# Moving three small Hadamard products and one normaliser inside an attention and feed-forward kernel

### Which function is being tuned?

```python
x = hidden                                     # (4, 512, 512) f32
sa, ca, ga, sb, cb, gb = (silu(c) @ wmod) split in 6; |ga|, |gb| at least 0.25
h = layernorm(x) * (1 + ca) + sa
q, k, v = h @ W.T + bias, 16 heads of 32
qp, kp = elu(q) + 1, elu(k) + 1
attn = (qp @ (kp.T @ v)) / (qp @ sum(kp) + 1e-6)
x = x + ga * (attn @ o_w.T + o_b)
h = layernorm(x) * (1 + cb) + sb
hidden = fwht(silu(h @ W1.T) * (h @ W3.T))     # Walsh-Hadamard over 2048
x = x + gb * (hidden @ W2.T)
```

### What was edited?

Batch b >= 1 multiplies its first chunk behind key tile 3 instead of 0, its second behind query tile 1 instead of in the value tiles, and its third behind output tile 3 instead of in front of the output tiles. The transposes, splits, evacuations, loads and stores move with them on VectorE, ScalarE and the DMA queue. The normaliser of batch 0, its epsilon and its reciprocal move from the start of batch 1 to batch 0, in front of the transposes of batch 1's input. The tables of buffer use are reordered to match (left out here).

```diff
--- before
+++ after
...
@@ -473,6 +473,7 @@
             sp.dma_start(g_dram, gr[:, :, :]).then_inc(st_g, 16)
             for b in range(NB):
                 if b >= 1:
+                    load_chunk(chunk_at(b, 1))
                     store_chunk(chunk_at(b, 0))
                 if b >= 2:
                     load_ga(b)
@@ -492,15 +493,11 @@
                     sp.wait_ge(kv_full, KT * NB)
                     for i in range(2):
                         sp.dma_start(x1res[i][:, :, :], x1_of(i)).then_inc(ld_x1[i], 16)
-                if 1 <= b < NB - 1:
-                    load_chunk(chunk_at(b + 1, 0))
-                    store_chunk(chunk_at(b, 2))
                 if b + 1 < NB:
                     sp.wait_ge(tr_full, tr_at[("h", b + 1, KT - 1)] + 1)
                 if b + 2 < NB:
                     load_xa(b + 2)
                 if b == 0:
-                    load_chunk(chunk_at(1, 1))
                     sp.wait_ge(wmx_used, 4)
                     sp.wait_ge(col_ps, 1)
                     sp.wait_ge(st_g, 16)
@@ -511,9 +508,10 @@
                         store_x1(b - 1, t)
                     if t >= 1:
                         load_xt(b, t - 1)
-                    if t == 2 and 1 <= b < NB - 1:
-                        load_chunk(chunk_at(b + 1, 1))
                 load_xt(b, TT - 1)
+                if 1 <= b < NB - 1:
+                    load_chunk(chunk_at(b + 1, 0))
+                    store_chunk(chunk_at(b, 2))
             sp.wait_ge(xob_ready, NB * TT)
             sp.dma_start(gb_bc[:, :, :], g_dram[:, 1, :].partition_broadcast(P)).then_inc(ld_gb, 16)
             sp.wait_ge(pj_full, len(pj_at))
@@ -716,11 +714,11 @@
                 key_weight(kt)
 
             for b in range(NB):
-                if b >= 1:
+                if b >= 2:
                     normaliser(b - 1)
                 for t in range(TT):
                     project_tile("k", b, t)
-                    if t == 0 and b >= 1:
+                    if t == 3 and b >= 1:
                         hadamard(chunk_at(b, 0))
                     if t == 1 and b == 1:
                         pe.wait_ge(ld_wmx, 48)
@@ -737,8 +735,6 @@
                     attend(b - 1, 0)
                 for t in range(TT):
                     project_tile("v", b, t)
-                    if t == 2 and b >= 1:
-                        hadamard(chunk_at(b, 1))
                     if t < TT - 1 and b >= 1:
                         attend(b - 1, t + 1)
                     if b == 0 and t == 1:
@@ -751,14 +747,18 @@
                     pe.wait_ge(had_step, 14)
                 for t in range(2):
                     project_tile("q", b, t)
+                if b >= 1:
+                    hadamard(chunk_at(b, 1))
                 key_values(b)
                 for t in range(2, TT):
                     project_tile("q", b, t)
-                if b >= 1 and chunk_at(b, 2) is not None:
-                    hadamard(chunk_at(b, 2))
-                for t in range(TT):
+                for t in range(TT):
+                    if b == 0 and t == 0:
+                        normaliser(0)
                     if b >= 1:
                         project_tile("o", b - 1, t)
+                    if t == TT - 1 and b >= 1 and chunk_at(b, 2) is not None:
+                        hadamard(chunk_at(b, 2))
                     if transposed_after(b, t):
                         if b + 1 < NB:
                             transposes("h", b + 1, xa, transposed_after(b, t))
@@ -945,7 +945,9 @@
             act.wait_ge(mod_ready, 2)
             modulate("h", 0)
             for b in range(NB):
-                if b >= 1:
+                if b >= 2:
+                    if chunk_at(b - 1, 2) is not None:
+                        chunk_out(chunk_at(b - 1, 2))
                     normaliser_epsilon(b - 1)
                 for t in range(TT):
                     if t == 1 and b >= 1:
@@ -958,8 +960,8 @@
                     feature_exp(("k", b, t))
                     if b == 0:
                         weight_to_hi(VW, t)
-                    if t == 0 and b >= 1:
-                        chunk_out(chunk_at(b, 0))
+                    if t == 2 and b >= 1:
+                        chunk_to_hi(chunk_at(b, 0))
                     if t >= 1:
                         to_hi(("k", b, t - 1))
                 if b >= 1:
@@ -969,8 +971,8 @@
                         to_hi(("a", b - 1, t))
                     if t == 0:
                         to_hi(("k", b, TT - 1))
-                    if t == 1 and b >= 1:
-                        chunk_to_hi(chunk_at(b, 1))
+                    if t == 0 and b >= 1:
+                        chunk_out(chunk_at(b, 0))
                     if b == 0 and t == 2:
                         act.wait_ge(wmx_used, 1)
                         mod_to_rows(zb, 0)
@@ -980,20 +982,20 @@
                     if b == 0:
                         for kt in range(2 * t, min(2 * t + 2, KT)):
                             weight_to_hi(QW, kt)
+                for t in range(TT):
                     if t == 2 and b >= 1:
                         chunk_out(chunk_at(b, 1))
-                for t in range(TT):
                     feature_exp(("q", b, t))
+                    if t == 0 and b >= 1:
+                        chunk_to_hi(chunk_at(b, 1))
                     if t >= 1:
                         to_hi(("q", b, t - 1))
-                    if t == 2 and b >= 1 and chunk_at(b, 2) is not None:
-                        chunk_to_hi(chunk_at(b, 2))
                     if t == 2:
                         act.wait_ge(st_ready, KT * (b + 1))
                         nc.scalar.activation(st_hi[:, :], st32[:, :], ACT.Copy).then_inc(st_hi_done, 1)
                 to_hi(("q", b, TT - 1))
-                if b >= 1 and chunk_at(b, 2) is not None:
-                    chunk_out(chunk_at(b, 2))
+                if b == 0:
+                    normaliser_epsilon(0)
                 if b + 1 < NB:
                     modulate("h", b + 1, range(2))
                     if b == 0:
@@ -1003,7 +1005,8 @@
                     if b == 0:
                         for kt in range(KT):
                             weight_to_hi(OW, kt)
-                    chunk_to_hi(chunk_at(b + 1, 0))
+                    if b >= 1:
+                        chunk_to_hi(chunk_at(b, 2))
             act.wait_ge(mod_ready, 4)
             modulate("h2", 0, range(2))
             normaliser_epsilon(NB - 1)
@@ -1289,13 +1292,13 @@
                         modulation(3, ab[:, KT * NB:], 1.0)
                     if b >= 1 and t == 1:
                         inverse_lo(b - 1)
+                        chunk_transpose(chunk_at(b, 0))
                 if b == 0:
                     weight_to_lo(VW, TT - 1)
                 else:
+                    chunk_to_lo(chunk_at(b, 0))
                     attention(b - 1, 0)
                 feature(("k", b, TT - 1))
-                if b >= 1:
-                    chunk_transpose(chunk_at(b, 1))
                 for t in range(TT):
                     value_lo(b, t)
                     if b == 0:
@@ -1304,8 +1307,8 @@
                     else:
                         if t < TT - 1:
                             attention(b - 1, t + 1)
-                    if t == 1 and b >= 1:
-                        chunk_to_lo(chunk_at(b, 1))
+                    if t == 3 and b >= 1:
+                        chunk_transpose(chunk_at(b, 1))
                     if t == 3 and b == 0:
                         dve.wait_ge(g_ps, 1)
                         gate(0, kv_bank[0][0:NB, :], 0)
@@ -1317,22 +1320,24 @@
                     if t == 0:
                         statistics(n, ln_src)
                     if t == 1:
+                        if b >= 1:
+                            chunk_to_lo(chunk_at(b, 1))
                         mean_variance(n)
                     if t == 2:
-                        if b >= 1 and chunk_at(b, 2) is not None:
-                            chunk_transpose(chunk_at(b, 2))
                         key_value_state(b)
                         for u in range(TT):
                             normalise(n, u, ln_src, ln_src)
                     if t == 3:
                         dve.wait_ge(st_hi_done, b + 1)
                         nc.vector.tensor_tensor(st_lo[:, :], st32[:, :], st_hi[:, :].bitcast(F32), ALU.subtract).then_inc(st_split, 1)
-                        if b >= 1 and chunk_at(b, 2) is not None:
-                            chunk_to_lo(chunk_at(b, 2))
                 feature(("q", b, TT - 1))
                 if b == 1:
                     dve.wait_ge(st_g, 16)
-                for t in range(TT):
+                if b == 0:
+                    inverse(0)
+                for t in range(TT):
+                    if t == 1 and 1 <= b < NB - 1:
+                        chunk_transpose(chunk_at(b, 2))
                     if b == 0:
                         for kt in range(2 * t, min(2 * t + 2, KT)):
```

(17 more changed lines are left out.)

### What does the profiler show before the change?

The page is one execution under the profiler, slowest core; times in us unless marked ns, Lnnn a source line. Parts: engine busy times, 40 slices in busy tenths (PEclk is TensorE's granted clock), DMA queues, the critical chain, the costliest instruction groups (busy, mean ns, idle before and its releaser), DMA issues.

```text
span 860.6 us, 10704 instructions
## 1 busy us (share of the span) xinstructions
PE 812.6 (94%) x3609; PEld 649.4 (75%) x3609; DVE 421.9 (49%) x651; ACT 282.9 (33%) x453; POOL 372.5 (43%) x289
## 2 busy tenths in 40 slices
PE   6896998998999899999999999999999999999997
PEld 3773676776778578778888888888888888888885
DVE  4877455656667746534434334334434434443333
ACT  3546545455456334422212212122112112211111
POOL 4346224734745755655325424522532542442232
PEclk8999998999999999999999999999999999999999
DMA  8854411621454245111101101100200200000112
GB/s 238 179 134 151 119 50 49 195 62 50 139 123 142 97 155 129 23 39 24 26 25 23 27 26 19 30 24 10 39 11 18 44 0 24 0 0 1 49 53 94
DMA packets 134907, 56.86 MB, mean 66 GB/s; under 512 B 113484, under 2 KB 115536, under 8 KB 134872
## 3 DMA queue, kind: packets, MB, share of 16 engines
q1 hardware_dynamic: 134872, 56.42, 25.2%
HBM read 43.79 MB, written 12.60 MB: 66 GB/s over the span
## 4 chain that ended last, share of the span: by engine, by line
PE 81%; DVE 7%; ACT 4%; issue 3%; POOL 2%; DMA 2%; SPq 1%; POOLq 0%; DVEq 0%; ACTq 0%
PE bank L545 25%; PE bank L546 25%; PE bank L547 25%; PE bank L585 1%; PE bank L648 1%; DVE c_tr L1122 1%; DVE c_lo L1127 1%; DMA w_hadamard_scratch<-c_tr 1%; PE bank L676 1%; PE bank L661 1%; DMA wm<-in_L_wmod_dram 1%; ACT val L853 1%; DVE val L1149 1%; POOL h_lo L1477 1%; POOL f_lo L1461 1%
## 5 line engine op out<-in xcount | busy, mean ns | idle before, releaser
L378 POOL TENSOR_TENSOR x1res<-x1res,ot 128x512 f32<-128x512 f32 x126 | 163.1, 1295 | 204.4 <-DVE ot L1388 193.9
L545 PE MATMUL bank<-h_hi,f_hi 128*128 128x512 f32 x512 | 202.0, 395 | 2.1 <-POOL h_lo L1477 1.4
L547 PE MATMUL bank<-h_hi,f_lo 128*128 128x512 f32 x512 | 201.4, 393 | 0.0
L546 PE MATMUL bank<-h_lo,f_hi 128*128 128x512 f32 x512 | 201.4, 393 | 0.0
L1388 DVE TENSOR_TENSOR ot<-bank,gb_bc 128x512 f32<-128x512 f32 x128 | 87.9, 691 | 97.2 <-POOL x1res L378 59.9
L1402 DVE TENSOR_TENSOR hid<-bank,gate 128x512 f32<-128x512 f32 x64 | 44.2, 691 | 169.5 <-PE bank L547 166.0
L1030 ACT ACTIVATE gate<-bank 128x512 f32<-128x512 f32 x64 | 38.2, 597 | 235.8 <-PE bank L547 235.8
L545 PEld LDWEIGHTS bank<-h_hi,f_hi 128*128 128x128 f32 x512 | 96.5, 188 | 24.9 <-POOL h_lo L1477 2.2
L547 PEld LDWEIGHTS bank<-h_hi,f_lo 128*128 128x128 f32 x512 | 96.5, 189 | 21.8
L546 PEld LDWEIGHTS bank<-h_lo,f_hi 128*128 128x128 f32 x512 | 96.6, 189 | 21.6
L1035 ACT ACTIVATE hd_hi<-hid 128x512 fp32r<-128x512 f32 x64 | 40.5, 632 | 188.4 <-DVE hid L1402 188.4
(11 more groups left out here) (166 smaller groups left out, 1191.5 us busy)
## 6 DMA issues: line engine op xcount, KB each, us to landing
fraw<-in_L_ffn_W_dram SPq DMA_DIRECT2D x256, 32.0 KB, 1.9
wmx<-in_L_wmod_dram SPq DMA_DIRECT2D x4, 1024.0 KB, 5.1
c_raw<-in_L_ffn_W_dram SPq DMA_DIRECT2D x32, 128.0 KB, 2.9
xt<-_attn_hidden_states_dram SPq DMA_DIRECT2D x16, 256.0 KB, 2.9
w_hadamard_scratch<-c_tr SPq DMA_DIRECT2D x8, 512.0 KB, 4.2
x_scratch<-xt SPq DMA_DIRECT2D x16, 256.0 KB, 2.4
f2raw<-w_hadamard_scratch SPq DMA_DIRECT2D x8, 512.0 KB, 3.6
x1res<-x_scratch SPq DMA_DIRECT2D x4, 1024.0 KB, 7.4
```

Source lines behind the costliest of these rows:

```text
L378: eng.tensor_tensor(xr, xr, ot[:, t % 2, :], ALU.add).then_inc(added, 1)
L545: nc.tensor.matmul(o, l_hi, r_hi, start=first, stop=False)
L546: nc.tensor.matmul(o, l_hi, r_lo, start=False, stop=False)
L547: return nc.tensor.matmul(o, l_lo, r_hi, start=False, stop=last)
```

### What were the times without the change?

| | |
|---|---|
| median of 3 runs | 861.44 us |
| profiled execution | 862.31 us, span 860.6 us |
| TensorE busy | 812.6 us, 94% |
| VectorE, ScalarE, GpSimd busy | 421.9, 282.9, 372.5 us |
| mean granted clock of TensorE | 0.979 |
| chunk transpose on VectorE (c_tr), x8 | 1968 ns median |
| chunk store, issue to landing | 4.0 / 4.2 / 7.1 us |

### What did the forecast say?

TensorE bounds the first 260 us, its losses being waits: about 25 us of waits for 18.6, clock 5 for 6.6, normaliser perhaps 0.5 back, so 4 to 5 us slower: 866 us, range 857 to 873.

### What happened to the run time?

The kernel now needs 1.5% more time.

The changed kernel takes 877.78 us (median of 4 runs, 872.2 to 878.64) against 862.72 us (860.98 to 864.19, 4 runs): a ratio of 1.0154, interval 1.0132 to 1.0176, about 15 us slower. Slower was forecast, but by 4 to 5 us, and 877.8 lies above the range of 857 to 873.

A forecast was written before the change was run, and what follows sets the result against it.

The forecast's parts named there:

- 2.7 us behind the last key tile: In each of three batches, VectorE still has key bias (0.7), a feature (0.7) and c_lo (1.2) to do: TensorE waits, 8.3 us together.
- 2.2 us behind the second query tile: Three times, VectorE's transpose (2.0), statistics (2.5), feature and c_lo outlast two tiles (5.6 us): TensorE waits, 6.6 us together.
- 5 us behind the last output tile: Twice, c_lo follows the last residual, which waits for GpSimd's residual chain: TensorE waits, 10 us together.
- The sum: TensorE's waits in the changed kernel: 8.3 + 6.6 + 10, about 25 us, for 18.6 in the kernel before.
- TensorE 6 us and GpSimd 5 us earlier: At the last output tile TensorE comes some 6 us earlier, GpSimd about 5; the wait there was estimated at 5 us.
- 5 us of low clock: Low granted clock behind the two waits at the last output tile, 5 us together, for 6.6 in the kernel before.
- The normaliser: Moved in front of the transposes, it gives back perhaps 0.5 us.
- GpSimd's chain: Holds the last residual; if it moved as far forward as TensorE, output waits shrink to 2 us each, clock holds: 855 us.

### Why the prediction missed: right waits, too small a price

- **Main cause.** The change is slower because TensorE comes to each chunk's product before VectorE has made the chunk's low half. The waits for it grew from 16.9 us (six) to 26.8 us (eight), and the low clock behind them from about 6.6 to 12.4 us, against a loss of 15 us. The largest, 6.31 us behind the last output tile in two batches, comes from VectorE's order: the low half stands behind two residuals that wait for GpSimd's residual adds, though the high half it needs was ready 7 us earlier (143.5 against 150.45 us). Moving that low half in front of the third residual alone changed nothing (877.04 us), and moving the chunk's store and the next load in front of the last x1 stores alone changed nothing (877.33 us); both together gave 860.46 us, level with the 863.08 us measured beside it for the kernel before. GpSimd's residuals reach the chunks in two ways, through VectorE's order and through the DMA queue's. With the other low halves moved forward too, the same order on TensorE took 843.39 us. So the new order on TensorE does not make the kernel slow by itself: it is slow with what was left in front of the low halves and the store on VectorE, ScalarE and the queue. What the earlier low halves would give with the old order on TensorE was not measured.
- **The size of the waits was foreseen nearly right.** The forecast had 2.7 us behind the last key tile, measured 2.77 to 2.85; 2.2 us behind the second query tile, measured 1.90; 5 us behind the last output tile, measured 6.31. The sum was 25 us against 26.8 (three waits near 2.7 us are 8.1, where the forecast's sum has 8.3). Of the output wait some was luck: it was reckoned with TensorE 6 us and GpSimd 5 us earlier than in the kernel before. Measured in the first of the two batches, TensorE's last output product starts at 145.39 instead of 155.02 us and the last residual at 149.84 instead of 157.78, so 9.6 and 7.9 us earlier; both shifts were about 3 us too small, and only their difference enters the wait. The Trainium skill, TensorE: Matmul & The Clock Gate, section "Architectural detail", says that VectorE is strict FIFO. By that rule a ready operation cannot pass a waiting one; the trace agrees, with c_lo idle from 143.5 to 150.45 us behind two residuals.
- **The step that failed is the clock.** The forecast charged 5 us of low clock in the changed kernel, behind the two longest waits only, and so counted a gain of 1.6 us against the 6.6 us before. Measured, seven of the eight waits have a low clock behind them, each 1.7 to 2.0 us, 12.4 us in all. The two that it charged cost 3.8 us; five waits of 1.90 to 2.85 us, behind which it put no low clock, cost the other 8.6. In the kernel before, waits of 1.3 to 1.9 us had a clock of 1.00 behind them; in the changed kernel waits of 1.90 us twice had a clock of 0.83 over 10 us behind them. That step accounts for 7.4 us and the longer waits for 1.9. The normaliser, which gave back nothing instead of 0.5, and the kernel before, which took 862.72 us beside the changed one instead of 861.44, add 1.8. Together this is nearly all of the 11.8 us between 866 and 877.8.
- **That the wait lowers the clock was tested.** With 24 spare products in the 6.31 us wait, the clock behind it was 1.00 instead of 0.75 and 0.79. TensorE was at its lower level in part of such a stretch: successive 128x512 products start 0.43 us apart there and 0.23 us apart elsewhere. The Trainium skill, TensorE: Matmul & The Clock Gate, section "Part 1: The HAM clock gate", gives 1.2 and 2.4 GHz as the two levels and activity as what releases the upper one; the trace agrees with these 0.43 and 0.23 us. The time stayed at 876.46 us all the same: the waits behind the next key tiles grew from 2.84 and 2.85 to 3.82 and 4.75 us, and an earlier wait of 1.90 us, with 1.00 behind it in the changed kernel, had 0.79 over 8.1 us behind it.
- **What the forecast left out.** It had GpSimd's chain only in the residuals. The same chain also holds the last x1 store, and with it the chunk's store queued behind: with the third chunk's low half alone moved forward, VectorE waited 6.82 us for that store and TensorE 9.83 us. In the changed kernel this chain is hidden behind the first: with the store and the load alone moved forward the kernel took 877.33 us. So it did not alter the measured time, but it decides what a repair must touch.
- **The normaliser.** Forecast to give back perhaps 0.5 us. With it put back alone the kernel took 876.89 us, inside the spread of the changed kernel (872.2 to 878.64), and the next key tile started at the same time to 0.01 us.

### What carries over to other kernels?

When a product is moved behind a later tile to give its operand more time, look at where the operand's last step stands in its own engine's order: if it comes behind work that needs that same tile, the wait moves along. Price a wait of TensorE with the clock behind it; here that cost 1.7 to 2.0 us more behind seven of eight waits. When a repair of one wait gives nothing, look for a second chain from the same source before dropping it: here two steps gave under 1 us each alone, within the spread, and 17 us together.

### What was not expected of the hardware?

Waits of equal length did not always have the same price. The three waits of 1.90 us in the changed kernel were followed by clocks of 1.00, 0.83 and 0.83. The first of them was followed by 0.79 in the kernel with the spare products, whose order up to that wait is the same. Waits of about 3.1 us in the run with the third low half and the transfers moved had 1.00 behind them.

By the times of single runs, too, the price differs from execution to execution of one kernel. The ten times of the run with the third low half and the transfers moved spread over 9 us (855.99 to 865.24), more than the 2.7 us of the kernel before beside it (861.61 to 864.32, 13 runs). They fall into two groups: five of 855.99 to 858.62 us with a mean granted clock of 0.986 to 0.988, and five of 862.29 to 865.24 us with 0.978 to 0.982. The changed kernel's four times show the same: 872.2 us at 0.980, and 877.74 to 878.64 us at 0.971 to 0.973. So part of how far the forecast was off probably lies in the clock that these executions happened to get. Each kernel was traced in one execution only, so which waits kept their clock in the quicker ones, and why, stays open.
